# First transfers reordered in an eight-core transformer layer: tokens first, two weight blocks cast on chip, one vector transfer, mask made on chip

**Trace summary.** How to read it: one execution, slowest core, us unless ns; L and a number is a source line. 1 busy time by engine, 2 the same in 40 slices (tenths; PEclk the granted TensorE clock), 3 DMA queues, 4 the chain that set the end, 5 groups by cost and what they waited for, 6 DMA issues and landing times.

```text
span 5434.4 us, 61790 instructions; the slowest of 8 cores (5421.3 to 5434.4 us)
## 1 busy us (share of the span) xinstructions
PE 5382.5 (99%) x25856; PEld 2446.8 (45%) x25856; DVE 821.9 (15%) x1056; ACT 1089.6 (20%) x2156; POOL 60.8 (1%) x121
## 2 busy tenths in 40 slices
PE   7999999999999999999999999999999999999999
PEld 3444444444444444444444444444444444444444
DVE  4530000003352000000335200000034520000001
ACT  1741011010174110110027300100102721101100
POOL 1000000000000000000000000000000000000000
PEclk9999999999999999999999999999999999999999
DMA  7566666668221222222422222222242122222222
GB/s 175 136 156 154 155 148 154 152 152 216 92 78 70 78 78 78 77 72 77 152 81 78 78 78 78 73 75 78 78 155 86 63 86 76 73 77 78 78 85 102
DMA packets 83694, 557.75 MB, mean 103 GB/s; under 512 B 9616, under 2 KB 9696, under 8 KB 21984
## 3 DMA queue, kind: packets, MB, share of 16 engines
q1 hardware_dynamic: 56448, 406.87, 21.0%
q0 software_dynamic: 14304, 100.79, 11.3%
q10 hardware_dynamic: 12672, 46.14, 2.4%
HBM read 536.96 MB, written 117.44 MB: 120 GB/s over the span
## 4 chain that ended last, share of the span: by engine, by line
PE 98%; DMA 1%; DVE 0%; issue 0%; ACTq 0%; DVEq 0%; ACT 0%; SPq 0%
PE PSF L264 95%; PE PSF L340 2%; DMA Br<-xf 1%; PE PSF L306 0%; DMA Br<-x 0%; PE PSF L291 0%; PE PSB L276 0%; DVE Br L511 0%; DVE stats L393 0%; ACTq L598 0%; DVE stats L394 0%; DVE xn_f L414 0%; DVE Br L405 0%; DVE QA L487 0%; DVE Br L518 0%
## 5 line engine op out<-in xcount | busy, mean ns | idle before, releaser
L264 PE MATMUL PSF<-Ar,wbuf 128*128 128x512 bf16 x10240 | 2215.4, 379 | 0.0
L264 PE MATMUL PSF<-Br,wbuf 128*128 128x512 bf16 x8192 | 1768.8, 379 | 0.0
L264 PEld LDWEIGHTS PSF<-Ar,wbuf 128*128 128x128 bf16 x10240 | 1001.0, 98 | 1202.5
L264 PEld LDWEIGHTS PSF<-Br,wbuf 128*128 128x128 bf16 x8192 | 801.6, 98 | 966.5
L264 PE MATMUL PSF<-xn_f,wbuf 128*128 128x512 bf16 x5120 | 1121.2, 380 | 4.1 <-DVE xn_f L414 2.5
L264 PEld LDWEIGHTS PSF<-xn_f,wbuf 128*128 128x128 bf16 x5120 | 496.2, 98 | 601.9 <-issue 9.3
L511 DVE SCALAR_TENSOR_TENSOR Br<-PSF,v_bproj,Br 128x512 f32<-128x512 f32 x64 | 46.3, 748 | 3620.0 <-DMA Br<-xf 2693.0
L593 ACT ACTIVATE Ar<-PSF,v_h2s 128x512 bf16<-128x512 f32 x256 | 176.5, 690 | 1591.6 <-PE PSF L264 1591.6
L587 ACT ACTIVATE Br<-PSF,v_h1s 128x512 bf16<-128x512 f32 x256 | 176.5, 689 | 1561.2 <-PE PSF L264 1561.2
L461 DVE SCALAR_TENSOR_TENSOR Ar<-PSF,v_w2s,Br 128x512 bf16<-128x512 f32 x256 | 191.3, 750 | 381.8 <-PE PSF L264 360.4
L578 ACT ACTIVATE Br<-Br,nmax 128x128 f32<-128x128 f32 x512 | 200.1, 392 | 1.3
(11 more groups left out here) (44 smaller groups left out, 663.5 us busy)
## 6 DMA issues: line engine op xcount, KB each, us to landing
wbuf<-h_bf SPq DMA_DIRECT2D x192, 1024.0 KB, 4.9
wbuf<-w_bf SPq DMA_DIRECT2D x72, 1024.0 KB, 5.0
wbuf<-h POOLq DMA_DIRECT2D x64, 1024.0 KB, 9.9
h_bf<-wbuf SPq DMA_DIRECT2D x64, 1024.0 KB, 3.9
wbuf<-w POOLq DMA_DIRECT2D x24, 1024.0 KB, 12.2
w_bf<-wbuf SPq DMA_DIRECT2D x24, 1024.0 KB, 7.2
wbuf<-wqkv_bf SPq DMA_DIRECT2D x18, 1024.0 KB, 6.0
Br<-xf ACTq DMA_DIRECT2D x32, 512.0 KB, 12.6
```

Source lines behind the costliest of these rows:

```text
L264: mm = pe.matmul(out=PSF[:, n % 4, :], lhsT=weights(i, kc, jj), rhs=rhs[:, kc, sub * N:(sub + 1) * N], start=(kc == 0), stop=(kc == nk - 1))
```

**Starting point.**

| what | value |
|---|---|
| time, median of 3 runs | 5438.63 us (5437.69 to 6408.28) |
| time of the profiled execution | 5436.38 us |
| span of its slowest core | 5434.4 us (cores: 5421.3 to 5434.4) |
| TensorE busy | 5382.5 us, 99% of the span, 25856 matmuls |
| VectorE, ScalarE, GpSimd busy | 821.9 us, 1089.6 us, 60.8 us |
| granted TensorE clock, mean of each core | 0.998 to 0.999 |

**Computes.**

```python
xn = layernorm(x)
qkv = xn @ Wqkv.T + bqkv
q, k, v = heads(qkv)                       # [batch*head, 16, 64]
attn = softmax(mask + hd**-0.5 * q @ k.T)  # mask blocks by groups of 4 positions
a = merge(attn @ v) @ Wproj.T + bproj
h = silu(xn @ w1.T * w1s) * (xn @ w2.T * w2s)
h = gelu(h @ h1.T * h1s)
h = gelu(h @ h2.T * h2s)
out = x + a + h @ w3.T * w3s
```

**Modification.** The four passes stay as they are; what changes is what is done before and in the first eight groups of the first pass. All eight token tiles get a place of their own (tiles 4 to 7 in `Ar`, not yet in use), and SyncE's queue issues every first transfer in one fixed order with no waits: tiles 0 to 3, unit 0 in two halves in f32, half of unit 1, tiles 4 and 5, the other half, tiles 6 and 7. GpSimd casts unit 0 to bf16 in eight pieces and ScalarE casts unit 1; each is a condition of the first matmul group that reads the piece. ScalarE, not VectorE, copies the first eight transposes out of `PSB`. VectorE normalises tiles 4 to 7 between the first evictions, and TensorE transposes one of them after each of the groups 4 to 7. The seven vectors come in one transfer on ScalarE's queue. The mask is made by GpSimd in place. GpSimd issues unit 2 and the later ones only after tile 7 has landed.

```diff
+    def stage(i):
+        return Ar[:, 8 + 8 * i:16 + 8 * i, :].rearrange("p a b -> p (a b)").bitcast(F32)
     def xt(n):
+        if 4 <= n < G:
+            return Ar[:, 2 * (n - 4):2 * (n - 4) + 2, :].rearrange("p a b -> p (a b)").bitcast(F32)
...
         def unit_in(i):
+            if i < 2:
+                return (a_c1 if i else g_c0), CH
...
         @block.gpsimd
-            g.affine_select(out=m16[:, :, :], ...)
+            for kc in range(CH):
+                if kc % 4 == 0:
+                    g.wait_ge(ws[0][kc // 4], 16)
+                g.tensor_copy(out=wbuf[:, 0, kc * 512:(kc + 1) * 512],
+                              in_=stage(0)[:, kc * 512:(kc + 1) * 512]).then_inc(g_c0, 1)
+            g.memset(mask[:, :, :], 0.0).then_inc(mk, 1)
+            (two affine_select of mask, 128x512 f32)
+            g.wait_ge(xs[G - 1], 16)
-            for i in range(NU):
+            for i in range(2, NU):
                 ...
                 g.dma_start(out=wbuf[:, i % NSLOT, :], in_=w_in[name][j, :, :]).then_inc(wc[i % NSLOT], 16)
-                if i == 1:
-                    (seven vector transfers, eight mask transfers)
         @block.sync
-            for n in range(G):
-                if n >= 4:
-                    s.wait_ge(d_xn, n - 3)
-                s.dma_start(out=xt(n), in_=x_in[n * P:(n + 1) * P, :]).then_inc(xl[n % 4], 16)
+            for n in range(4):
+                first_x(n)
+            for i, h in ((0, 0), (0, 1), (1, 0)):
+                first_w(i, h)
+            for n in (4, 5):
+                first_x(n)
+            first_w(1, 1)
+            for n in (6, 7):
+                first_x(n)
         @block.tensor: group
+                    if n % 4 == 0 and n < 8:
+                        pe.wait_ge(unit_in(i)[0], kc + 1)
         @block.tensor: pass
-                            if n == 4:
-                                for k in range(4, G):
-                                    x_transposes(k)
                             for jj in range(4):
                                 group(n, i, jj, xn_f, sub, p_qk)
                                 n += 1
+                                if 4 < n <= G:
+                                    x_transposes(n - 1)
         @block.vector
-            for n in range(G):
-                if n + 1 < G:
+            for n in range(4):
+                if n < 3:
                     layer_norm(n + 1)
                 normalise(n)
-                if n:
-                    xn_copy(n - 1)
-            xn_copy(G - 1)
...
+                            if m in (1, 2, 4, 5):
+                                k = {1: 4, 2: 5, 4: 6, 5: 7}[m]
+                                layer_norm(k)
+                                normalise(k)
         @block.scalar
+            def first_copy(n):
+                s.wait_ge(p_xt, n + 1)
+                s.activation(out=xn_f[:, :, n * P:(n + 1) * P],
+                             in_=PSB[:, :].rearrange("p (c t) -> p c t", c=CH),
+                             func=AF.Copy).then_inc(a_xf, 1)
+            def cast(h):
+                s.wait_ge(ws[1][h], 16)
+                for kc in range(4 * h, 4 * h + 4):
+                    s.activation(out=wbuf[:, 1, kc * 512:(kc + 1) * 512],
+                                 in_=stage(1)[:, kc * 512:(kc + 1) * 512], func=AF.Copy).then_inc(a_c1, 1)
+            s.dma_start(out=vecs[:, :], in_=vecs_in).then_inc(lv, 16)
-            for n in range(G):
-                rstd_of(n)
+            rstd_of(0)
+            for n in range(1, 4):
+                rstd_of(n)
+                first_copy(n - 1)
+            first_copy(3)
+            cast(0)
+            rstd_of(4)
+            rstd_of(5)
+            cast(1)
+            rstd_of(6)
+            first_copy(4)
+            rstd_of(7)
+            for n in range(5, G):
+                first_copy(n)
```

More of the change, by code:

```diff
@@ L66, in build_nc @@
         w_sc[name] = nc.dram_tensor(name + "_bf", [O // OU, P, BLK], BF16, kind="Internal").ap()
-    vecs_in = {k: nc.dram_tensor(k, [P, n], F32, kind="ExternalInput").ap() for k, n in VECN.items()}
+    vecs_in = nc.dram_tensor("vecs", [P, sum(VECN.values())], F32, kind="ExternalInput").ap()
     def sb(name, shape, dt):
@@ L76, in build_nc @@
     wbuf = sb("wbuf", [P, NSLOT, BLK], BF16)
-    vec = {k: sb("v_" + k, [P, n], F32) for k, n in VECN.items()}
+    vecs = sb("vecs_sb", [P, sum(VECN.values())], F32)
+    vec, at_col = {}, 0
+    for k, nv in VECN.items():
+        vec[k] = vecs[:, at_col:at_col + nv]
+        at_col += nv
     stats6 = sb("stats6", [P, 2, 12], F32)
@@ L83, in build_nc @@
     id_bf = sb("id_bf", [P, P], BF16)
-    m16 = sb("m16", [16, 4, 16], F32)
     mask = sb("mask", [P, 4, P], F32)
@@ L139, in build_nc @@
         xl = [sem("xl%d" % i) for i in range(4)]
+        xs = [sem("xs%d" % i) for i in range(G)]
+        a_xf = sem("a_xf")
+        ws = [[sem("ws%d%d" % (i, h)) for h in range(2)] for i in range(2)]
+        g_c0, a_c1 = sem("g_c0"), sem("a_c1")
         d_st, d_mv, a_ln, a_rs, d_xn, p_xt, d_xf = (
@@ L162, in unit_in @@
         def unit_in(i):
+            if i < 2:
+                return (a_c1 if i else g_c0), CH
             if i < NU:
-                return wc[i % NSLOT], 16 * (i // NSLOT + 1)
+                return wc[i % NSLOT], 16 * (i // NSLOT + (1 if i % NSLOT >= 2 else 0))
             return wl[i % NSLOT], 16 * ((i - NU) // NSLOT + 1)
@@ L205, in _ @@
         def _(g):
[L206 to L209, removed]
+            g.memset(id_bf[:, :], 0.0).then_inc(cst, 1)
+            g.memset(epsv[:, :], 1e-5).then_inc(cst, 1)
+            g.wait_ge(cst, 2)
             g.affine_select(out=id_bf[:, :], in_=id_bf[:, :], compare_op=ALU.not_equal, fill=1.0,
                             base=0, pattern=[[-1, P]], channel_multiplier=1).then_inc(cst, 1)
[L212 to L215, removed]
-            for i in range(NU):
+            for kc in range(CH):
[4 more added lines that the diff above has]
+            g.memset(mask[:, :, :], 0.0).then_inc(mk, 1)
+            g.wait_ge(mk, 1)
+            g.affine_select(out=mask[:, :, :], in_=mask[:, :, :], compare_op=ALU.is_ge, fill=-1e30,
+                            base=0, pattern=[[0, 4], [-4, 32], [0, 4]], channel_multiplier=1).then_inc(mk, 1)
+            g.wait_ge(mk, 2)
+            g.affine_select(out=mask[:, :, :], in_=mask[:, :, :], compare_op=ALU.is_ge, fill=-1e30,
+                            base=15, pattern=[[0, 4], [16, 8], [0, 16]],
+                            channel_multiplier=-1).then_inc(mk, 1)
+            g.wait_ge(xs[G - 1], 16)
+            for i in range(2, NU):
                 name, j = UNITS[i]
@@ L222, in _, with first_x, first_w @@
                 g.dma_start(out=wbuf[:, i % NSLOT, :], in_=w_in[name][j, :, :]).then_inc(wc[i % NSLOT], 16)
-                if i == 1:
[L224 to L228, removed]
         @block.sync
         def _(s):
-            for n in range(G):
-                if n >= 4:
-                    s.wait_ge(d_xn, n - 3)
-                s.dma_start(out=xt(n), in_=x_in[n * P:(n + 1) * P, :]).then_inc(xl[n % 4], 16)
+            def first_x(n):
+                s.dma_start(out=xt(n), in_=x_in[n * P:(n + 1) * P, :]).then_inc(xs[n], 16)
+            def first_w(i, h):
+                s.dma_start(out=stage(i)[:, h * 2048:(h + 1) * 2048],
+                            in_=w_in["wqkv"][i, :, h * 2048:(h + 1) * 2048]).then_inc(ws[i][h], 16)
+            for n in range(4):
[7 more added lines that the diff above has]
+                first_x(n)
             for i in range(NU):
@@ L271, in x_transposes @@
                 if n == 0:
-                    pe.wait_ge(cst, 6)
+                    pe.wait_ge(cst, 3)
+                elif n <= G:
+                    pe.wait_ge(a_xf, n)
                 else:
-                    pe.wait_ge(d_xf, n)
+                    pe.wait_ge(d_xf, n - G)
                 for j in range(CH):
@@ L318, in _ @@
                     for sub in range(2):
-                        if pair == 0:
-                            pe.wait_ge(d_xf, G * p + 4 * (sub + 1))
+                        if pair == 0 and p == 0:
+                            pe.wait_ge(a_xf, 4 * (sub + 1))
+                        if pair == 0 and p:
+                            pe.wait_ge(d_xf, G * (p - 1) + 4 * (sub + 1))
                         for w in range(2):
                             i = base + 2 * pair + w
-                            if n == 4:
-                                for k in range(4, G):
-                                    x_transposes(k)
-                            pe.wait_ge(*unit_in(i))
+                            if i >= 2:
+                                pe.wait_ge(*unit_in(i))
                             for jj in range(4):
@@ L389, in layer_norm @@
                 s = n % 2
-                v.wait_ge(xl[n % 4], 16 * (n // 4 + 1))
+                if n < G:
+                    v.wait_ge(xs[n], 16)
+                else:
```

(25 more changed lines are left out.)

**Estimate beforehand.** The prediction took TensorE, busy for 99% of the span, as the bound, so only start idle time could return: group 8 at 41.5 instead of 57.2 us saves 15.7 us, giving 5423 us, 0.3% less, within 5408 to 5438.

**Outcome.** Change in run time: -0.19%.

| | before | after |
|---|---|---|
| lowest time of 20 runs | 5437.07 us | 5427.23 us |
| median of 20 runs | 5439.18 us | 5519.6 us |
| profiled execution, span of its slowest core | 5434.4 us | 5426.0 us |
| eviction of group 8 begins, median of the 8 cores | 60.8 us | 50.4 us |

The ratio of the times is 0.9981, 95% interval 0.9972 to 0.9990: the change gives 10.3 us of 5438 us.

What follows compares the result with a forecast made beforehand.

Steps and rivals of the forecast that it cites:

- the transfers set the start: Start of the kernel: TensorE waits for token tiles while tiles and casting transfers share the engines; some 43 us are lost.
- 15.7 us forecast: Saving at the start of group 8: 41.5 us after the change against 57.2 us before.
- The weights at hand set the first group, at 16 us: First matmul groups: unit 0 near 16 us, eight GpSimd pieces done near 19, groups 0 to 3 from about 16 to 26.
- Group 4 ends near 31 us: Group 4: ScalarE's 0.6 us cast pieces sit behind tile 5's statistics, themselves behind eviction 2; it ends near 31 us.
- Groups 5 to 7 take about 3.5 us each: Groups 5 to 7 alternate with transpose and copy, about 3.5 us each, so group 8 starts near 41.5 us.
- The kernel before would start group 8 at 57.2 us: Kernel before: group 4 started at 50.17 us, so group 8 would have come at 57.2.
- The later units stay ahead of TensorE: After the start: the later weight units move with group 8 and stay ahead of TensorE.
- The feared slow case, GpSimd casts at 2.9 us a piece: GpSimd casts at 5.6 ns per element: unit 0 ready at 38 us, group 8 near 60, time 5442 us.

**Why the prediction was right, and where its size was off.**

**The main cause.** The gain of 10.3 us (ratio 0.9981) is made before the first matmul group, which began at 20.9 us instead of 32.7; of these 11.8 us, 10.45 are left at group 8. They have two parts.

- *Tile 3 reaches VectorE 4.4 us sooner, at 13.6 us instead of 18.0,* because no casting transfer is in flight beside the first tiles. This is shown by putting such transfers back. With everything of the change kept but units 0 and 1 loaded by casting transfers from the start, the lowest time was 5438.2 us against 5437.7 before: nothing left. With everything kept and only units 2 and 3, not needed until later, issued at the start, it was 5437.9 against 5436.5: again nothing left. In both, tile 3 came at about 25 us on the slowest core.
- *The first group follows tile 3 by 7.3 us instead of 14.7,* because VectorE no longer takes the statistics of tiles 4 and 5 ahead of the copy of tile 3. This is read from the traces: in all three kernels with the old order of VectorE the first group began 3.7 us after the statistics of tile 5 on every core, wherever that fell (28.0 to 44.4 us); in five kernels with the new order it began 7.3 to 7.6 us after those of tile 3, and in a sixth, with its weights late, it waited for them. With plain loading put into the kernel before, tile 3 came at 13.0 us and the first group at 47.7. The old order put back into the change, or the new order put into the kernel before, was not run.

So by size the second part is the larger, 7.4 of 11.8 us, but it counts because tiles 4 and 5 are late, and they are late by the same shared loading (the casting queue had 75.4% of the DMA engines' time from 10 to 26 us). The two kernels with casting transfers put back come out level with the kernel before by coincidence: their tile 3 is 7 us later than before, and the new order gives about as much back.

Casting itself is hardly the cost. With units 0 and 1 cast by DMA but issued after tile 3, the time was 5429.6 us in one run: most of the gain, without any cast on chip. What loading the weights plainly adds, some 2 to 4 us, is not separated there from the order of the later tiles.

The prediction said that the transfers set the start, since tiles and casting transfers shared the engines: right, but it took the fourth tile as what the first group waited for, and did not see that VectorE's order made it wait for two more. The Trainium skill, page "DMA: Bandwidth & Descriptors", section "Queues, rings and completion order", says that each DMA engine takes turns between the queues with work, a packet at a time. The trace of the kernel before agrees: from 10 to 20 us the casting queue had 173 packets and the plain queue 173. But the casting packets took 77.9% of the engines' time and the tiles' 22.6%, each 3.4 times as long (1.29 MB written, so 2.6 MB read, against 0.64 MB). So a tile of 512 KB took about 8 us, 65 GB/s, beside a casting transfer, where the same queue alone delivered one within 2.3 us. By bytes read the casting queue (331 GB/s of its time) was no slower than the plain queue in the change (3.24 MB in 99.5% of the same 10 us, 326 GB/s).

**The sum: 15.7 us forecast, 10.45 us found at group 8 on the trace.** The terms:

- *The weights at hand set the first group, at 16 us.* This is the term that was furthest off. GpSimd's cast took 0.61 us a piece, not the estimated 1 us, and the first half of unit 0 was in at 16.0 us; but the first group started at 20.9, behind the chain of four tiles. Each took 2.28 us: eight transposes (1.01 us, against 0.61 us in most tiles later) and ScalarE's copy (1.02 us), which share one buffer and so take turns, with VectorE's own work for a tile of the same length. The prediction had counted transfers and casts and left this chain out: 4.9 us.
- *Group 4 ends near 31 us.* It ended at 36.0. TensorE waited 3.5 us for the second half of unit 1, which stood on ScalarE behind the statistics of tile 5: the prediction named this queue, but placed it 5 us too early, since everything had started later. The Trainium skill, page "PSUM — Partial Sum Buffer", section "Engine vs sequencer instructions", calls ScalarE's queue strictly first in, first out; the trace agrees, with the cast starting at 33.10 right behind the step at 32.99. Yet the wait was not what cost the time: with that half cast by GpSimd instead, group 4 did not wait, TensorE idled 5.45 us before tile 5's transposes, and the time was the same (9.9 us under before).
- *Groups 5 to 7 take about 3.5 us each.* They took 48.34 - 36.0 = 12.3 us, 4.1 each: eviction and statistics on VectorE, two small steps on ScalarE and normalisation on VectorE follow one another, and the copies stood behind those steps. With the copies of tiles 4 and 5 put ahead of them the kernel came to 12.2 us under before by the lowest times, about 2 us better than the change, with intervals that overlap; tile 7's normalisation then came last.
- *The kernel before would start group 8 at 57.2 us.* Its granted clock was 0.82 in the mean from 50 to 60 us: the first eight matmuls from 50.17 us came 0.43 us apart instead of 0.22. Group 8's eviction began at 60.8 us, so group 8 started near 59: about 1.8 us in favour of the change that the prediction left out.

Group 8 at 48.3 instead of 41.5 us (-6.8) and the later mark of the kernel before (+1.8) make 15.7 into 10.7, which is the measured gain within 0.5 us. That the forecast time, 5423 us against 5427 to 5428 measured, is off by 5 us and not by 6.8 is luck: the mark of the kernel before was read 1.8 us too early.

*The later units stay ahead of TensorE:* right; behind group 8 TensorE waited for no weight transfer, and for VectorE 13.7 us in all (13.5 before).

*The feared slow case, GpSimd casts at 2.9 us a piece:* did not come; a piece of 512 columns took 0.61 us, so the rate of the small select on 64 elements was no guide.

**The parts do not add up.** On the kernel before, removing the fifteen small transfers cost 11 us by the lowest times, since it let the casting transfers start 1.2 us and units 2 and 3 10 us sooner, and tile 2 came at 18.0 us instead of 10.3 and tile 5 at 42.0 instead of 29.0. Plain loading on the kernel before cost 17 us, since tile 4 then waited behind 4 MB of weights, and VectorE's order made tile 2's copy wait for tile 4. Neither part gains by itself; the gain comes with own places for all tiles, VectorE's new order and units 2 and 3 held back, of which only the last was undone alone.

**Open.** The packets suggest that any transfer with packets as long, on another queue, would slow the tiles as much as a casting one; that was not tried. VectorE's new order alone on the kernel before was not run either. An estimate from the rows (tile 3 at 17.98 us and 7.3 us behind it) puts its first group near 25.3 us, if unit 0 has landed by then, which would be most of the way to the change.

**What to carry to other kernels.**

At a start that is bound by loading, ask of every transfer not only when it is needed but what it slows while in flight: a prefetch issued early on another queue took back the whole gain here. Put the first operands on one queue in the order of use and let prefetches wait on a landed tile; with the rest of the change in place, that gave most of the gain without any cast on chip (5429.6 us). Look also at what an engine that works in order takes up before the first result: here VectorE's statistics of two tiles that the first group does not read held it back for 7.4 us. When the loads get faster, re-derive the start from the chain of compute steps per tile, because that is what ends last then.

**What the runs showed of the hardware.**

- A plain queue beside casting transfers of GpSimd: one 512 KB tile in 8 us (17.47 to 25.48 us), against 2.3 us or less without them; the DMA engines were full (share 0.99) in both cases. In the kernel before, from 10 to 20 us, both queues had 173 packets, and the casting queue's took 77.9% of the engines' time.
- The head start of the casting queue counts: issued at 2.0 us, with two units or four, it put tile 2 at 17.1 to 18.0 us on the slowest core of three kernels; issued at 3.3 us, at 10.3.
- On the same bytes read the end was the same: tile 7 had landed by 32 us with units 0 and 1 cast by DMA and with them loaded plainly in f32 (31.97 and 32.07 us).
- A cast of 128x512 from f32 to bf16 took 0.61 us on GpSimd and 0.61 us on ScalarE (medians of eight).
